# Stores before the next head's loads, GpSimd released by the maxima, and a projection loaded three chunks ahead

### Which function is being tuned?

```python
def _L0_conv_ref(x, conv_w, ..., qkv_w, qkv_b, proj_w, proj_b):
    ...                                       # x_norm = layernorm(x); local_q = layernorm(bn(conv7x7(x)))
    q, k, v = split(x_norm @ qkv_w.T + qkv_b) # 8 heads of 48, N = 48 * 48 = 2304 tokens
    q = q + local_q
    attn = softmax(einsum('bhnd,bhmd->bhnm', q, k) * scale)
    out = einsum('bhnm,bhmd->bhnd', attn, v)
    out = out.transpose(0, 2, 1, 3).reshape(B, N, C)
    out = out @ proj_w.T + proj_b
    return x_flat + out
```

### What was edited?

In the attention stage the SyncE queue stores the last result of the head before ahead of the loads of the next head, no longer behind them; GpSimd's accumulating DMA is asked for 12 steps after the products' end, not 5; and GpSimd's subtraction waits until VectorE has done the maxima of the step after, no longer until VectorE's own subtraction of the same step. In the projection the loads of o have three buffers and those of x four, and run three chunks ahead; stores move from the SyncE queue to ScalarE's; and VectorE finishes a chunk's result before it normalises the chunk to come.

```diff
-    TAKE_AT, ADD_AT = LAG, LAG + 5
+    TAKE_AT, ADD_AT = LAG, LAG + 12
...
             for h in range(NHEAD):
+                if h:
+                    store(h * PAIRS - 1)
                 if h + 1 < NHEAD:
                     load(h + 1)
-                if h:
-                    store(h * PAIRS - 1)
                 row(h, 1)
...
             def lo_of(h, n):
                 pool.wait_ge(e_hi_made, h * STEPS + n + 1)
-                pool.wait_ge(lo_dve, h * STEPS + n + 1)
+                pool.wait_ge(m_free, min(h * STEPS + n + 2 + AHEAD, NHEAD * UNITS))
...
-        o_c = sb("o_c", [P, 2, CT, CHUNK])
+        o_c = sb("o_c", [P, 3, CT, CHUNK])
-        res = sb("res", [P, 3, CT, CHUNK])
+        res = sb("res", [P, 4, CT, CHUNK])
...
             def load(it):
-                at_least(sp, normed, (it - 1) * CT)
+                at_least(sp, normed, (it - 2) * CT)
-                at_least(sp, y_made, (it - 2) * CT)
+                at_least(sp, y_made, (it - 3) * CT)
...
-            for it in range(2, S + 2):
-                if it < S:
-                    load_r(it)
-                    load(it)
-                s = it - 2
-                at_least(sp, stored, s * 16)
-                sp.wait_ge(y_made, s * CT + CT)
-                sp.dma_start(chunk_of(y, s), yt[:, s % 2]).then_inc(stored, 16)
+            load_r(2)
+            for it in range(3, S):
+                load(it)
+                load_r(it)
...
+            def store(s):
+                at_least(act, stored, s * 16)
+                act.wait_ge(y_made, s * CT + CT)
+                act.dma_start(chunk_of(y, s), yt[:, s % 2]).then_inc(stored, 16)
             for it in range(S):
...
+                if it >= 2:
+                    store(it - 2)
...
             for it in range(S + 1):
...
-                if it + 1 < S:
-                    normalise(it + 1)
                 if it >= 1:
                     s = it - 1
                     at_least(dve, stored, (s - 1) * 16)
...
+                if it + 1 < S:
+                    normalise(it + 1)
```

More of the change, by code:

```diff
@@ L1069, in load @@
                 at_least(sp, o_in, it * 16)
-                at_least(sp, normed, (it - 1) * CT)
-                sp.dma_start(o_c[:, it % 2], chunk_of(o, it)).then_inc(o_in, 16)
+                at_least(sp, normed, (it - 2) * CT)
+                sp.dma_start(o_c[:, it % 3], chunk_of(o, it)).then_inc(o_in, 16)
                 at_least(sp, res_in, it * 16)
-                at_least(sp, y_made, (it - 2) * CT)
-                sp.dma_start(res[:, it % 3], chunk_of(x, it)).then_inc(res_in, 16)
+                at_least(sp, y_made, (it - 3) * CT)
+                sp.dma_start(res[:, it % 4], chunk_of(x, it)).then_inc(res_in, 16)
             def load_r(it):
@@ L1087, in _ @@
             load(1)
+            load(2)
             for part, made in enumerate((inv_hi, inv_lo)):
@@ L1132, in _ @@
                                    bias=vb[:, t:t + 1]).then_inc(hi_made, 1)
+                if it >= 2:
+                    store(it - 2)
+            store(S - 2)
+            store(S - 1)
         @block.vector
@@ L1148, in normalise @@
                     dve.wait_ge(spread, it * CT + t + 1)
-                    dve.tensor_tensor(o_n[:, it % 2, t], ps_r[:, t, 0:CHUNK], o_c[:, it % 2, t], ALU.mult).then_inc(normed, 1)
+                    dve.tensor_tensor(o_n[:, it % 2, t], ps_r[:, t, 0:CHUNK], o_c[:, it % 3, t], ALU.mult).then_inc(normed, 1)
             normalise(0)
@@ L1167, in _ @@
                         dve.scalar_tensor_tensor(out=yt[:, s % 2, t], in0=ps_y[:, t, 0:CHUNK], scalar=pb[:, t:t + 1],
-                                                 in1=res[:, s % 3, t], op0=ALU.add, op1=ALU.add).then_inc(y_made, 1)
+                                                 in1=res[:, s % 4, t], op0=ALU.add, op1=ALU.add).then_inc(y_made, 1)
+                if it + 1 < S:
+                    normalise(it + 1)
         @block.tensor
```

### What does the profiler show before the change?

The page is one execution under the profiler, slowest core; times in us unless marked ns, Lnnn a source line. Parts: engine busy times, 40 slices in busy tenths (PEclk is TensorE's granted clock), DMA queues, the critical chain, the costliest instruction groups (busy, mean ns, idle before and its releaser), DMA issues. The chain is left out here.

```text
span 5338.5 us, 108322 instructions
## 1 busy us (share of the span) xinstructions
PE 4881.5 (91%) x40040; PEld 4459.6 (84%) x40040; DVE 3970.6 (74%) x6610; ACT 3826.8 (72%) x5470; POOL 1758.8 (33%) x1995
## 2 busy tenths in 40 slices
PE   7889989999999999999999999997768889999999
PEld 7879987888888888888888888886668888989898
DVE  4456649998999899989898989996545446565656
ACT  6755547998999899989898989996137753535353
POOL 0013334555555555555555555554000000000000
PEclk9989998999999999999999999998889999999999
DMA  4458864232323233332323232322654411111111
GB/s 132 126 155 294 282 232 77 40 61 45 58 48 56 51 52 55 52 54 50 57 47 60 47 59 45 62 39 57 200 170 123 124 37 41 41 47 35 54 28 49
DMA packets 473515, 445.88 MB, mean 84 GB/s; under 512 B 274753, under 2 KB 447297, under 8 KB 466465
## 3 DMA queue, kind: packets, MB, share of 16 engines
q1 hardware_dynamic: 439200, 391.76, 30.8%
q0 software_dynamic: 6144, 14.16, 2.1%
q10 hardware_dynamic: 27648, 33.04, 1.7%
HBM read 258.33 MB, written 180.19 MB: 82 GB/s over the span
## 5 line engine op out<-in xcount | busy, mean ns | idle before, releaser
L841 POOL TENSOR_TENSOR a_e_lo<-a_e_full,a_e_hi 128x320 fp32r<-128x320 f32 x1728 | 1531.2, 895 | 1218.7 <-DVE a_e_lo L894 977.0
L902 DVE TENSOR_REDUCE a_mx_part<-a_ps_m 128x2 f32<-128x768 f32 x1711 | 1635.9, 956 | 243.6 <-PE a_ps_m L948 236.9
L865 ACT ACTIVATE a_e_full<-a_ps_s 128x768 f32<-128x768 f32 x1728 | 1407.4, 814 | 265.2 <-PE a_ps_s L965 253.3
L867 ACT ACTIVATE a_e_hi<-a_ps_s 128x768 fp32r<-128x768 f32 x1728 | 1397.9, 809 | 0.0
L986 PE MATMUL a_ps_o<-a_e_hi,a_v 64*112 64x384 f32 x6912 | 1251.3, 347 | 103.7 <-POOL a_e_lo L841 80.4
L986 PE MATMUL a_ps_o<-a_e_lo,a_v 64*112 64x384 f32 x6912 | 1227.5, 338 | 2.2 <-issue 2.2
L894 DVE TENSOR_TENSOR a_e_lo<-a_e_full,a_e_hi 128x448 fp32r<-128x448 f32 x1728 | 1139.9, 660 | 13.4 <-ACT a_e_hi L867 8.9
L948 PE MATMUL a_ps_m<-a_k_hi,a_q_hi 48*128 48x384 f32 x3422 | 734.6, 417 | 77.0 <-DVE a_mx_part L902 52.2
L986 PEld LDWEIGHTS a_ps_o<-a_e_hi,a_v 64*112 64x112 f32 x6912 | 674.8, 175 | 153.7 <-issue 94.5
L986 PEld LDWEIGHTS a_ps_o<-a_e_lo,a_v 64*112 64x112 f32 x6912 | 667.8, 177 | 3.6 <-issue 2.5
L965 PE MATMUL a_ps_s<-a_q_hi,a_k_hi 49*128 49x384 f32 x3456 | 620.6, 343 | 2.0 <-DVE a_mx_part L902 2.0
(11 more groups left out here) (149 smaller groups left out, 7215.8 us busy)
## 6 DMA issues: line engine op xcount, KB each, us to landing
local<-c_res ACTq DMA_DIRECT2D x192, 168.0 KB, 2.3
v<-n_v SPq DMA_DIRECT2D x24, 1344.0 KB, 7.6
a_v<-v SPq DMA_DIRECT2D x32, 1008.0 KB, 16.6
a_k_hi<-k_hi SPq DMA_DIRECT2D x64, 432.0 KB, 6.7
a_k_lo<-k_lo SPq DMA_DIRECT2D x64, 432.0 KB, 12.8
c_band_raw<-in_taps SPq DMA_DIRECT2D x768, 24.0 KB, 2.0
c_x_raw<-in_x_conv SPq DMA_DIRECT2D x96, 144.0 KB, 2.2
n_xc<-in_x_tok SPq DMA_DIRECT2D x24, 576.0 KB, 6.7
```

Of the source, the lines that this page charges most:

```text
L841: pool.tensor_tensor(side(e_lo, e, mine), side(e_full, full(h, n), mine), f32(side(e_hi, e, mine)), ALU.subtract).then_inc(lo_pool, 1)
L865: act.activation(e_full[:, full(h, n)], ps_s[:, n % 2, :, 0:CHUNK], ACT.Exp, scale=float(HD) ** -0.5).then_inc(e_made, 1)
L867: act.activation(e_hi[:, e], ps_s[:, n % 2, :, 0:CHUNK], ACT.Exp, scale=float(HD) ** -0.5).then_inc(e_hi_made, 1)
L902: dve.tensor_reduce(mx_part[:, g % 2, :, i, piece:piece + 1], max_banks(number), AX.X, ALU.max).then_inc(m_free, 1)
```

### How fast was the old version?

| | value |
|---|---|
| time, median of 3 | 5307.3 us |
| profiled execution, its own time / span | 5340.24 us / 5338.5 us |
| PE, DVE, ACT, POOL busy, share of the span | 91%, 74%, 72%, 33% |
| 2000 to 2010 us (attention): PE, DVE, ACT busy | 9.96, 9.26, 9.76 us |
| granted TensorE clock, 2000 to 2014 us / 2014 to 2020 us | 1.00 / 0.72 |
| next head's v load, from issue to landing | 16.7 us, 1008 KB |
| projection: first us of three chunk stores in a row (L1102) | 3811.26, 3820.25, 3828.96 |
| projection, 3720 to 3920 us: DMA share | 0.54 to 0.65 |

### Did it help?

Change in run time: +0.27%.

The changed kernel took 5329.3 us (median of 10 runs, 5319.6 to 5334.2) beside 5315.9 us for the kernel before on the same chips (10 runs): ratio 1.0027, 95% interval 1.0019 to 1.0036. It is slower, by 13 us, a quarter of a per cent. The two profiled executions fall the other way, 5324.5 us of span after and 5338.5 before; the profiled one of before was the slowest of its kernel, 24 us over its median, so the traces are read here for where time sits, and totals are taken from the timed runs.

The account below looks back on a forecast made before the run. The prediction took TensorE, VectorE and ScalarE as nearly full in the attention, leaving only each head's stall to move. It summed 5307 + 105 (attention) - 60 (projection) = 5352 us, range 5270 to 5430.

Parts of the forecast that it names:

- The old stall: Attention: GpSimd's wait for a late store, then TensorE's for GpSimd, with low clock some 4.7 us a head, goes.
- The loads start when the store is out: Attention, SyncE queue: with the store first, the next head's loads start at about 1999 instead of 1990.12 us.
- The rows come late: Attention: eight row DMAs behind the loads stall TensorE 5 to 7.5 us a head; net loss likeliest 105 us.
- Its own dates: Attention, one head: last row DMA lands at 2023.5 to 2026.5 us, the row being needed near 2019.
- When the row is needed: Attention: row turned at 2008.29 us, needed eight steps of about 1.5 us later less TensorE's lead, near 2019.
- the DMA behind v: Attention, SyncE queue: gets through 20.1 us after the first load, so at 2016.5 to 2019 us after the change.
- The low clock: Attention: reduced TensorE clock after a stall costs about 1.7 us a head, with the old stall and the new.
- GpSimd beside VectorE is neutral: Attention: GpSimd's new wait lets it start beside VectorE's subtraction; no effect, since VectorE is released first.
- The projection gains 60 us: Projection: results first and deeper loads cut a chunk from 9 to about 6.4 us, 60 us off 24 chunks.
- two terms of like size: Whole kernel: attention's likeliest loss of 105 us against the projection's gain of 60 us.
- The strongest case for the other side: Attention: rows pass once v's issue leaves the queue, both stalls vanish, about 5100 us; chance of faster 0.25.

### Why the direction held and the size did not

The main cause: the last store of a head has to wait for that head's last result, and with this store first in the queue the next head's loads start 8.9 us later in the head than before. VectorE makes a row of maxima that the next scores need, and the eight small DMAs that put it in place stand behind these loads, 1008 KB of v last, in both kernels. In the kernel before, the last of the eight was out 7.2 us after VectorE had turned the row (the median of 30 heads); in the changed kernel, where the row is turned when the loads still hold the queue for some 9 us, it was out after 14.3 us. TensorE waits for the row in 30 of 31 heads, 129 us in all. Putting the loads back ahead of the store, and leaving the rest of the change, brought the kernel from 5329 to 5112 us (6.9 us from the turning of the row to its last DMA); moving only the rows ahead of the loads brought it to 5117 (5.5 us). The projection's part alone gained 62 us (5314.5 to 5252.2). What the attention lost is the difference between the changed kernel and the one with the new projection alone: 5329.3 - 5252.2 = 77 us. So +77 and -62 make +15, and +13 was measured.

Point by point:

- *The old stall, some 4.7 us a head, goes.* Right. TensorE's idle time for GpSimd fell from 80.4 us to 0.5. With no stall of either kind (loads back in front, GpSimd asking for its accumulating DMA seven steps later) the attention took 2738 us; with the old one it took 2873 to 2886, 4.4 to 4.8 us more for each of 31 heads. The forecast of 4.7 us was well priced.
- *The loads start when the store is out, and the rows behind them come late.* Right, and this decided the sign.
- *The rows come late by 5 to 7.5 us a head; with 1.7 us of low clock that is 2 to 4.5 us more than the old stall, likeliest 105 us in all.* This is the step that failed: a mis-sized term. It measured 77 us, 2.5 us a head where 3.4 was the likeliest, because TensorE waited 129.3 us / 31 = 4.2 us a head. Half of the 30 waits are shorter than 5.0 us, and the longest is 5.5: of the range forecast only the lower end occurs. (Its own dates, 2023.5 less 2019, give 4.5 us for that end and not 5.)

  When the row is needed was forecast rightly, 20 us after the first load; in the trace TensorE stops for it after 20.2 us, the median. The queue was free sooner than forecast. The prediction read from one head of the kernel before that the DMA behind v is through 20.1 us after the first load. In that trace it is 19.8 us in the middle of 30 heads (18.5 to 20.6). In the changed kernel the last row DMA was out 23.8 us after the first load (22.6 to 24.8), and less 5.5 us for eight issues the queue opened after 18.3. There v enters the queue 4.8 us after the first load and not 6.3, since it no longer waits for the last products of the head before; that this is what opens the queue sooner is argued, not shown.

  The low clock, on the other side, was priced too low: for the same 27,648 matmuls of the attention TensorE was busy 2724 us at a mean granted clock of 0.96, and 2655 us at 0.99 without a stall, 2.3 us a head where 1.7 was forecast. In all, the attention is 2949 - 2738 = 211 us longer than without a stall, 6.8 us a head; the forecast, waiting and clock together, was 6.7 to 9.2.
- *GpSimd beside VectorE is neutral.* Right in this kernel: with GpSimd's old wait put back the time is 5333 us, within 4 us of the changed one. Without the stall it was not tried.
- *The projection gains 60 us, a chunk going from 9 to 6.4 us.* Right in sum: 62 us. A chunk takes 5.7 us, which is better than forecast. But the first matmul comes 34.3 us after the last product of the attention, where it came after 29.2; that a third pair of loads now stands ahead of the inverses' stores may be the cause, but it was not tried.

The sum was a difference of two terms of like size, so 28 us on one of them, most of the miss, turned a forecast of +45 into +13 (the forecast's 5352 us stands on 5307, the median of three runs; ten runs of the kernel before gave 5316). The measured 5329 us lies inside the range that was given, 5270 to 5430. That the sign held is in part luck: the two terms ended 15 us apart, less than the error on one of them. The strongest case for the other side, about 5100 us with both stalls gone, did not happen in this kernel, but its figure was right: the two orders without a stall took 5112 and 5117 us.

Not tried apart: the order alone, without the later accumulating DMA; the later accumulating DMA alone on the kernel before; and the three edits of the projection one by one.

### What carries over to other kernels?

When a transfer that has to wait for a result is moved up in a queue, everything behind it starts later: ask what small and urgent DMA stands behind the big load, and when it will be ready. Here a row of 0.4 KB behind a 1 MB load was held as long as a store of 144 KB had been. The old stall needed no change of order: with the loads left in front, GpSimd asking for the store seven steps later and its subtraction released by the maxima, the kernel with the new projection went from 5252 to 5112 us. (The release by the maxima made no measurable difference in the changed kernel, so the later asking is the likely one of the two.) And a length read from one head of 32 deserves a look at the others before it goes into a difference of two terms.

### What did the runs show of the hardware?

The hold behind the nine loads of a head, v last, is much the same whatever is held. Taking the end of the first issue behind v, less the time that such an issue takes in a free queue, what stands behind v got out 13.2 us after v's issue in the kernel before (the median of 30 heads; a store of 144 KB), 13.5 us in the changed kernel (row DMAs of 0.4 KB), 12.6 us with the loads put back in front and 14.2 us with the rows moved ahead (a store in both). After the first of the nine loads that is 18.3 to 19.5 us, just as steady, so these runs don't tell whether v alone or all nine set it. The Trainium skill, "DMA: Bandwidth & Descriptors", section "Queues, rings and completion order", says that on each DMA engine the descriptors of a ring are taken in ring order. No view here follows a single DMA engine, so no run here shows it; in one head of the changed kernel v, issued at 2024.86, had landed 17.1 us later, near 2042.0, and TensorE, which waited for the row DMAs behind it, went on at 2045.11.

VectorE was not slowed by GpSimd's starting beside it (618 ns a subtraction, and 641 with GpSimd's old wait put back); GpSimd was stretched, from 884 to 1143 ns. The timeline of one step of the changed kernel:

```profile
2036.33 0.61 DVE L894 TENSOR_TENSOR a_e_lo<-a_e_full,a_e_hi 128x448 fp32r<-128x448 f32 x1
...
2036.54 1.13 POOL L841 TENSOR_TENSOR a_e_lo<-a_e_full,a_e_hi 128x320 fp32r<-128x320 f32 x1 [0.37 <-DVE a_mx_part L902]
...
2036.95 0.96 DVE L902 TENSOR_REDUCE a_mx_part<-a_ps_m 128x2 f32<-128x768 f32 x1
```

VectorE's subtraction takes its usual 0.61 us from 2036.33; GpSimd starts at 2036.54 and takes 1.13 us, where it takes 0.88 when it starts behind VectorE's subtraction, and ends 0.73 us after VectorE's end. The Trainium skill, "SBUF — State Buffer", section "Who interferes with whom", states that a VectorE instruction with two SBUF inputs contends with a GpSimd instruction that reads SBUF, that the port pair they share is an exclusive lock, and that the order of issue decides who blocks. The trace agrees with who loses: VectorE started 0.21 us earlier and kept its time. Had GpSimd stood still until VectorE's end and then taken its 0.88 us, it would have ended 0.88 us after VectorE; it ended 0.15 us sooner than that.
